# Attention with probabilities times values on two 64-column tiles of TensorE, one group of four heads on each

### What is the reference?

```python
sim  = einsum('bhqd,bhkd->bhqk', q, k) / sqrt(8)      # b=4, h=16, q=512, k=77, d=8
attn = softmax(where(mask, neg_inf, sim), axis=-1)
out  = einsum('bhqk,bhkd->bhqd', attn, v)             # probabilities times values
x    = x + tanh(g_xattn) * (out.reshape(4, 512, 128) @ W_O + b_O)
x    = x + tanh(g_ffn) * ffn(layernorm(x))            # 8 experts, 2 picked, and a shared one
```

### What was edited?

The five products of a half, each with 128 weight columns, become six with 64. Each has the values (32 columns) and the ones (32 columns) of one group of four heads, and writes one half of the accumulator's partitions: group 0 the partitions 0 to 63, group 1 those from 64 on. Chunk 2 has rows of both groups and is multiplied twice. The six stand one behind the other, with alternating groups, at the step at which the half's last product stood before. The chunks of a half are scored in the order 0, 3, 1, 4, 2, and `PROB` has seven slots and not four. The numerators of a half now lie in two pieces of 32 partitions, as do the denominators, so Ln and the multiplication into `AT` are two instructions each, and the last half's reciprocals are taken over all 128 partitions.

```diff
-PR = 4
+PR = 7
+ORDER = [0, 3, 1, 4, 2]
+UNITS = [(0, 0), (3, 1), (1, 0), (4, 1), (2, 0), (2, 1)]
...
-            def weigh(n):
-
-                b, i = n // CH, n % CH
-                half, c = i // NC, i % NC
-                rows = chunk_rows(c)
-                if c == 0 and 2 * b + half >= 2:
-                    pe.wait_ge(at_ready, 2 * b + half - 1)
-                if i == 0:
+            def weigh(m):
+
+                b, half = m // 2, m % 2
+                if m >= 2:
+                    pe.wait_ge(at_ready, 2 * (m - 1))
+                if half == 0:
                     pe.wait_ge(den_ready, b + 1)
-                    pe.wait_ge(drained, DRAIN[("vr", b, 0)] + 1)
-                if i == NC - 1:
                     pe.wait_ge(drained, DRAIN[("vr", b, 1)] + 1)
-                pe.wait_ge(exp_ready, n + 1)
-                last = pe.matmul(acc[(2 * b + half) % 2][:], VBD[0:rows, b % QB, c, half], PROB[0:rows, n % PR],
-                                 start=(c == 0), stop=(c == NC - 1))
-                last.then_inc(pv_done, 1)
+                pe.wait_ge(exp_ready, NC * m + NC)
+                for c, q in UNITS:
+                    rows, n = chunk_rows(c), NC * m + ORDER.index(c)
+                    pe.matmul(acc[m % 2][2 * GR * q:2 * GR * q + 2 * GR, :], VBD[0:rows, b % QB, c, 2 * half + q].rearrange("p t n -> p (t n)"),
+                              PROB[0:rows, n % PR], start=(c in (0, 3)), stop=(c == 2)).then_inc((pv_lo_done, pv_hi_done)[q], 1)
...
                 if LAG <= now < CHUNKS + LAG:
-                    weigh(now - LAG)
+                    if (now - LAG) % NC == NC - 1:
+                        weigh((now - LAG) // NC)
...
             def inverse(b, half):
...
-                act.activation(LD[num], acc[n % 2][den, :], ACT.Ln).then_inc(ln_ready, 1)
-                act.wait_ge(ln_ready, n + 1)
+                act.wait_ge(pv_lo_done, 3 * (n + 1))
+                act.activation(LD[2 * GR * half:2 * GR * half + GR], acc[n % 2][GR:2 * GR, :], ACT.Ln).then_inc(ln_ready, 1)
+                act.wait_ge(pv_hi_done, 3 * (n + 1))
+                act.activation(LD[2 * GR * half + GR:2 * GR * half + 2 * GR], acc[n % 2][3 * GR:, :], ACT.Ln).then_inc(ln_ready, 1)
...
             def normalise(b, half):
...
-                v.tensor_tensor(AT[num], acc[n % 2][num, :], RD[num], ALU.mult).then_inc(at_ready, 1)
+                for q in range(2):
+                    rows = slice(GR * (2 * half + q), GR * (2 * half + q + 1))
+                    v.tensor_tensor(AT[rows], acc[n % 2][2 * GR * q:2 * GR * q + GR, :], RD[rows], ALU.mult).then_inc(at_ready, 1)
...
             def last_normalise(part):
...
-                step(v.reciprocal(RD[num, toks], acc[n % 2][den, toks]))
+                step(v.reciprocal(RD[:, toks], acc[n % 2][:, toks]))
                 v.wait_ge(o_done, B - 1)
-                last = v.tensor_tensor(AT[num, toks], acc[n % 2][num, toks], RD[num, toks], ALU.mult)
...
+                for q in range(2):
+                    v.tensor_tensor(AT[GR * (2 + q):GR * (3 + q), toks], acc[n % 2][2 * GR * q:2 * GR * q + GR, toks],
+                                    RD[2 * GR * q + GR:2 * GR * q + 2 * GR, toks], ALU.mult).then_inc(at_ready, 1)
```

More of the change, by code:

```diff
@@ L75 @@
 MAXJ = [(0, 6), (6, 12), (12, 16)]
+ORDER = [0, 3, 1, 4, 2]
+UNITS = [(0, 0), (3, 1), (1, 0), (4, 1), (2, 0), (2, 1)]
+LO = [1, 1, 2, 2, 3]
+HI = [0, 1, 1, 2, 3]
 def chunk_rows(c):
@@ L157, in ffn_chunk, with hid_slot @@
     return b, (k - 1) % FC if b < B - 1 else k
+def hid_slot(n):
+    return (n % HR + NC) % PR
 def build(nc, x, ctx, mask, mask_t, g_att, g_ffn, w_q, b_q, b_qx, w_k, b_k, w_v, b_v, w_o, b_o,
@@ L193, in build @@
         VER = sb("VER", [P, NC, B])
-        BD = sb("BD", [P, NC, H // 2, DH])
+        BD = sb("BD", [P, NC, H, DH])
         MK = sb("MK", [KR, HG])
@@ L216, in build @@
         KX = sb("KX", [KR + MR, QB, G * GS], F32R)
-        VBD = sb("VBD", [P, QB, NC, 2, P])
+        VBD = sb("VBD", [P, QB, NC, 4, 2, GR])
         MX = sb("MX", [P, B, NT, H])
@@ L279, in build @@
         t1_done = sem("t1_done"); q_done = sem("q_done"); bo_done = sem("bo_done")
-        s_done = sem("s_done"); pv_done = sem("pv_done");
+        s_done = sem("s_done"); pv_lo_done = sem("pv_lo_done"); pv_hi_done = sem("pv_hi_done")
         o_done = sem("o_done"); t2_done = sem("t2_done"); lg_done = sem("lg_done");
@@ L389, in _ @@
             rstd(MV1, VE1, RS1, 1, rs1_ready)
-            step(pool.memset(BD[:], 1.0))
-            step(pool.affine_select(out=BD[:], in_=BD[:], compare_op=ALU.is_ge, fill=0.0, base=0,
+            one = BD[:, :, 0:H // 2]
+            step(pool.memset(one, 1.0))
+            step(pool.affine_select(out=one, in_=one, compare_op=ALU.is_ge, fill=0.0, base=0,
                                     pattern=[[P, NC], [-LK, H // 2], [0, DH]], channel_multiplier=1))
-            pool.affine_select(out=BD[:], in_=BD[:], compare_op=ALU.is_ge, fill=0.0, base=LK - 1,
-                               pattern=[[-P, NC], [LK, H // 2], [0, DH]], channel_multiplier=-1).then_inc(const_ready, 2)
+            step(pool.affine_select(out=one, in_=one, compare_op=ALU.is_ge, fill=0.0, base=LK - 1,
+                                    pattern=[[-P, NC], [LK, H // 2], [0, DH]], channel_multiplier=-1))
+            pool.tensor_copy(BD[:, :, H // 2:], one).then_inc(const_ready, 2)
             pool.dma_start(GATES[:, 0:1], on_all(g_att, P)).then_inc(d_gate, 16)
@@ L418, in denominators @@
                 if b >= QB:
-                    pool.wait_ge(pv_done, CH * (b - QB + 1))
-                pool.tensor_tensor(VBD[:, b % QB].rearrange("p c a (t n) -> p c (a t) n", t=2)[:, :, 1:3], BD[:].rearrange("p c h d -> p c (h d)").unsqueeze(2).to_broadcast([P, NC, 2, D // 2]),
-                                   VER[:, :, b:b + 1].unsqueeze(3).to_broadcast([P, NC, 2, D // 2]), ALU.mult).then_inc(den_ready, 1)
+                    pool.wait_ge(pv_lo_done, 6 * (b - QB + 1))
+                    pool.wait_ge(pv_hi_done, 6 * (b - QB + 1))
+                pool.tensor_tensor(VBD[:, b % QB, :, :, 1],
+                                   BD[:].rearrange("p c (q h) d -> p c q (h d)", q=4),
+                                   VER[:, :, b:b + 1].unsqueeze(3).to_broadcast([P, NC, 4, GR]), ALU.mult).then_inc(den_ready, 1)
             pool.wait_ge(d_ffn, 16 * 7)
@@ L518, in exp @@
             def exp(n):
-                rows = chunk_rows(n % NC)
+                rows = chunk_rows(ORDER[n % NC])
                 act.wait_ge(s_done, n + 1)
                 if n >= PR:
-                    act.wait_ge(pv_done, n - PR + 1)
+                    m, i = (n - PR) // NC, (n - PR) % NC
+                    if ORDER[i] <= 2:
+                        act.wait_ge(pv_lo_done, 3 * m + LO[i])
+                    if ORDER[i] >= 2:
+                        act.wait_ge(pv_hi_done, 3 * m + HI[i])
                 act.activation(PROB[0:rows, n % PR], sring[n % 2][0:rows, :], ACT.Exp, scale=DH ** -0.5).then_inc(exp_ready, 1)
@@ L527, in inverse @@
                 n = 2 * b + half
-                num, den = (slice(0, 64), slice(64, P)) if half == 0 else (slice(64, P), slice(0, 64))
-                act.wait_ge(pv_done, NC * (n + 1))
-                act.activation(LD[num], acc[n % 2][den, :], ACT.Ln).then_inc(ln_ready, 1)
-                act.wait_ge(ln_ready, n + 1)
+                act.wait_ge(pv_lo_done, 3 * (n + 1))
+                act.activation(LD[2 * GR * half:2 * GR * half + GR], acc[n % 2][GR:2 * GR, :], ACT.Ln).then_inc(ln_ready, 1)
+                act.wait_ge(pv_hi_done, 3 * (n + 1))
+                act.activation(LD[2 * GR * half + GR:2 * GR * half + 2 * GR], acc[n % 2][3 * GR:, :], ACT.Ln).then_inc(ln_ready, 1)
+                act.wait_ge(ln_ready, 2 * (n + 1))
                 if n >= 2:
-                    act.wait_ge(at_ready, n - 1)
-                act.activation(RD[num], LD[num], ACT.Exp, scale=-1.0).then_inc(rd_ready, 1)
+                    act.wait_ge(at_ready, 2 * (n - 1))
+                both = slice(2 * GR * half, 2 * GR * half + 2 * GR)
+                act.activation(RD[both], LD[both], ACT.Exp, scale=-1.0).then_inc(rd_ready, 1)
             def x2h(b):
@@ L665, in keys_vr @@
                 if i == 0 and b >= QB:
[L666 to L669, removed]
+                    v.wait_ge(pv_lo_done, 6 * (b - QB + 1))
+                    v.wait_ge(pv_hi_done, 6 * (b - QB + 1))
+                v.tensor_tensor(VBD[:, b % QB, first:last, :, 0],
+                                bank[:, 0:(last - first) * D].rearrange("p (c q n) -> p c q n", q=4, n=GR),
+                                BD[:, first:last].rearrange("p c (q h) d -> p c q (h d)", q=4),
                                 ALU.mult).then_inc(drained, 1)
@@ L705, in normalise @@
                 n = 2 * b + half
-                num = slice(0, 64) if half == 0 else slice(64, P)
                 v.wait_ge(rd_ready, n + 1)
@@ L709, in normalise @@
                     v.wait_ge(o_done, b)
```

(55 more changed lines are left out.)

### Where does the old version spend its time?

How to read it: one execution, slowest core, us unless ns; L and a number is a source line. 1 busy time by engine, 2 the same in 40 slices (tenths; PEclk the granted TensorE clock), 3 DMA queues, 4 the chain that set the end, 5 groups by cost and what they waited for, 6 DMA issues and landing times.

```text
span 171.6 us, 2310 instructions
## 1 busy us (share of the span) xinstructions
PE 145.7 (85%) x714; PEld 105.7 (62%) x714; DVE 131.0 (76%) x364; ACT 72.3 (42%) x122; POOL 41.3 (24%) x63
## 2 busy tenths in 40 slices
PE   0079975499998799959987899999989989999993
PEld 0055744386765467627654446668778968888893
DVE  4895999399697967974999558538999996985661
ACT  3124789712575253763525355781212122122120
POOL 7619871532009100320043031200002110200000
PEclk9999995559999999999999999999999999999999
DMA  4890214100044102430000200000000010010011
GB/s 110 239 215 2 32 46 107 31 0 4 15 107 100 24 4 54 101 90 2 0 2 0 59 6 0 0 0 0 4 2 0 0 61 4 0 61 2 0 65 61
DMA packets 9451, 6.90 MB, mean 40 GB/s; under 512 B 3979, under 2 KB 7359, under 8 KB 9439
## 3 DMA queue, kind: packets, MB, share of 16 engines
q1 hardware_dynamic: 8719, 6.48, 14.6%
q0 software_dynamic: 288, 0.14, 0.6%
q10 hardware_dynamic: 432, 0.13, 0.3%
HBM read 2.55 MB, written 1.05 MB: 21 GB/s over the span
## 4 chain that ended last, share of the span: by engine, by line
PE 52%; DVE 28%; ACT 9%; issue 6%; DMA 2%; POOL 2%; DVEq 0%; ACTq 0%
PE acc L1033 11%; PE dring L1072 6%; PE sring L1072 6%; DVE MX L675 5%; DVE XN L629 4%; PE sring L1016 4%; PE dring L1115 4%; PE acc L1115 3%; PE dring L998 2%; PE dring L986 2%; ACT KX L504 2%; DVE ST L612 2%; ACT KX L515 2%; DVE RD L718 2%; DVE AR L867 2%
## 5 line engine op out<-in xcount | busy, mean ns | idle before, releaser
L1033 PE MATMUL acc<-PROB,VBD 128*128 128x512 f32 (+1 forms) x80 | 41.4, 599 | 0.0
L1016 PE MATMUL sring<-QX,KX 128*128 128x512 f32 (+1 forms) x48 | 32.8, 712 | 3.1 <-ACT QX L564 2.2
L523 ACT ACTIVATE PROB<-sring 128x512 f32<-128x512 f32 (+1 forms) x40 | 23.5, 595 | 25.8 <-PE sring L1016 25.6
L675 DVE TENSOR_REDUCE MX<-dring 128x6 f32<-128x462 f32 (+1 forms) x48 | 25.7, 578 | 6.4 <-PE dring L998 6.1
L574 ACT ACTIVATE XNT<-sring 128x512 f32<-128x512 f32 x20 | 12.0, 600 | 37.8 <-PE sring L1072 37.8
L998 PEld LDWEIGHTS dring<-KX,QX 96*128 96x128 f32 x80 | 14.9, 218 | 10.3 <-DVE MX L675 4.5
L998 PE MATMUL dring<-KX,QX 96*128 96x308 f32 (+1 forms) x80 | 18.6, 343 | 2.4 <-DVE MX L675 1.2
L1016 PEld LDWEIGHTS sring<-QX,KX 128*128 128x128 f32 (+1 forms) x48 | 9.3, 197 | 15.2 <-issue 10.5
L453 POOL TENSOR_TENSOR EX<-EULER,DM 128x4 f32<-128x4 f32 x4 | 4.0, 1008 | 49.7 <-DVE DM L772 49.7
L867 DVE TENSOR_TENSOR AR<-XNT,acc 128x512 f32<-128x512 f32 x16 | 11.0, 685 | 5.0 <-PE acc L1090 4.8
L1033 PEld LDWEIGHTS acc<-PROB,VBD 128*128 128x128 f32 (+1 forms) x80 | 12.9, 191 | 2.1 <-issue 1.0
(11 more groups left out here) (166 smaller groups left out, 288.7 us busy)
## 6 DMA issues: line engine op xcount, KB each, us to landing
QX<-QH SPq DMA_DIRECT2D x24, 64.0 KB, 2.0
X<-in_x SPq DMA_DIRECT2D x4, 256.0 KB, 4.7
QX<-QL SPq DMA_DIRECT2D x12, 64.0 KB, 2.0
QX<-MT SPq DMA_DIRECT2D x12, 64.0 KB, 2.1
out<-XN SPq DMA_DIRECT2D x3, 256.0 KB, 2.0
WGU<-in_L_ffn_Wg SPq DMA_DIRECT2D x1, 256.0 KB, 5.8
WGU<-in_L_ffn_Wu SPq DMA_DIRECT2D x1, 256.0 KB, 5.9
WD<-in_L_ffn_Wd SPq DMA_DIRECT2D x1, 256.0 KB, 3.0
```

Source lines behind the costliest of these rows:

```text
L523: act.activation(PROB[0:rows, n % PR], sring[n % 2][0:rows, :], ACT.Exp, scale=DH ** -0.5).then_inc(exp_ready, 1)
L675: v.tensor_reduce(MX[:, b, n // 3, h0:h1], bank[:, 0:(h1 - h0) * LK].rearrange("p (h k) -> p h k", k=LK), AX.X, ALU.max).then_inc(drained, 1)
L1016: last = pe.matmul(sring[n % 2][0:rows, :], KX[:, b % QB, at:at + rows], QX[:, b % QB, g], start=(k == 0), stop=(k == len(parts) - 1))
L1033: last = pe.matmul(acc[(2 * b + half) % 2][:], VBD[0:rows, b % QB, c, half], PROB[0:rows, n % PR], start=(c == 0), stop=(c == NC - 1))
```

### How long did it take before?

| | before |
|---|---|
| median of 3 runs | 174.01 us (173.66 to 174.47) |
| the profiled execution | 173.65 us, span 171.6 us |
| TensorE busy | 145.7 us, 85% |
| VectorE busy | 131.0 us, 76% |
| ScalarE busy | 72.3 us, 42% |
| chain that ended last | TensorE 52%, VectorE 28%, ScalarE 9% |
| the product L1033 | 80 instructions (two for each of 40 products), 41.4 us busy, 11% of the chain |

### What happened to the run time?

Change in run time: +10.6%.

The changed kernel takes 192.16 us (median of 4 runs, 191.94 to 194.59) where the kernel before took 174.24 us beside it: a ratio of 1.106 (95% interval 1.097 to 1.116), 17.9 us more. The profiled execution took 192.3 us, its span is 190.5 us.

A forecast was written before the change was run, and what follows sets the result against it. TensorE was taken to bound attention at its beginning and end, with VectorE as close to the limit in the middle. Terms of -6 + 3.4 + about 0.5 made some 2 us less than 174: 171.8 us, between 167.5 and 178.0.

The forecast's parts named there:

- Tiles overlap, about 3.0 us for a half: A half's products in attention: six 64-column products overlap, about 3.0 us against 4.3, 10 us less for eight halves; likely, 3 in 4.
- Products in one go cost perhaps 0.5 us in the worst places: Behind each burst in attention: ScalarE lacks scores, with only two score banks; three exponentials of 0.59 us then hold TensorE.
- Each normalisation is 0.69 us longer, 2.7 us in all, and 0.7 us at the end: VectorE: seven normalisations one instruction longer, about four where VectorE is the limit, 2.7 us; the last's two pieces add 0.7 us.
- Six of the 10 us that the tiles save reach the end, where TensorE sets the pace: Attention before 65 us and from 98 us on: some 24 products where TensorE sets the pace, worth about 6 us.
- The other side, 181 us through tiles that take turns: Attention: tiles take turns, TensorE does 7 us more, 5.2 us bursts starve VectorE and ScalarE; slower by over 0.5%: 0.30.

### Why was the prediction wrong?

It forecast 171.8 us, between 167.5 and 178.0, and the kernel takes 192.2 where the one before takes 174.2. The main cause is where the products stand: the six of a half in one go at its last step, and not spread over its steps. With the same tiles and the same split instructions, but the six products in three pairs, the kernel took 183.8 us, so one go costs 8.5 of the 17.9 us; the old 128-column products put in one go, without tiles and without split instructions, cost 20.0 us. The second cause is what the layout of the accumulator costs the engines behind it: the split of Ln and of the normalisation, put alone on the kernel before, took 181.2 us, 7.2 us more.

These figures do not simply add up, since what one part costs depends on the others (one go: 20.0 us with the old products, 8.5 us with the tiles). In three pairs 9.4 us were left; the 2.2 us above the 7.2 belong to the tiles, the order of the chunks and the slots together, which were not taken apart, and there the tiles brought no gain that reached the end. In one go they seem to have brought one: 17.9 us lost with tiles and split instructions, 20.0 us with neither.

**Tiles overlap, about 3.0 us for a half.** Right. Six products took 2.73 us at the full clock. The Trainium skill (TensorEngine Tiling (Array Packing), Key Properties) says that different tiles can work in parallel; the trace agrees with these 2.73 us, where 128-column products took 4.3. The Trainium skill (the same page and section) says that a change of tiling mode drains TensorE, which the prediction left out. The trace agrees as far as it goes: a score product behind the tiles takes 0.43 to 0.45 us at the full clock, one behind a 128-column product 0.23. In one go that comes once in a half, in three pairs three times.

**Products in one go cost perhaps 0.5 us in the worst places.** This is the step that failed most: against the three pairs it was 8.5 us. It counted three exponentials behind a burst (a half's products in one go) and nothing else. Before, one product of 0.86 us stood at each step and gave TensorE work while ScalarE and VectorE worked on what it waited for next. In one go, the others get no scores and no maxima during the burst, and TensorE has too little to do behind it: from 102 to 107 us it was busy 1.28 us of 5. Ln on ScalarE, standing in front of the exponentials, was not the cause: set later for three halves, the kernel took 193.7 us.

**The clock has no term in the sum.** The prediction took the full clock of before for granted. Behind five stretches in which TensorE had little to do, the granted clock fell to half, for about 31 us in all between 45 and 136 us, and a half's products then took up to 4.01 us, nearly what they cost before. Filled with 59 products whose results nobody reads, the kernel got faster, 186.8 us, so the clock is part of the loss. How large a part is only bounded: TensorE's pieces of the chain at half clock come to 25 us in the changed kernel, 16 us in three pairs, 16 us with the old products in one go and 6.8 us with the split instructions alone. As an estimate, half of each at most goes through the clock: 12 of 17.9 us, 8 of 9.4, 8 of 20.0 and 3.4 of 7.2. So the waits cost time by themselves, at least some 12 of the 20.0 us where the old products stand in one go, and they bring on the low clock, which makes them dearer; in three pairs it may be most of what is left. Filling does not settle it there (186.6 us, 3.2 us more), since the added products themselves took 11.9 us of the chain.

**Each normalisation is 0.69 us longer, 2.7 us in all, and 0.7 us at the end.** Mis-sized. The second Ln, 0.59 us, was not in the sum at all. Both pieces lie one behind the other between the last product of a half and the projection, with TensorE waiting at the end of it, and the longer wait also brings the clock down. Seven halves with 0.59 + 0.69 us come to 9.0 us; measured alone the pieces cost 7.2 us, where 3.4 were predicted.

**Six of the 10 us that the tiles save reach the end, where TensorE sets the pace.** Not seen in the three pairs. TensorE's full busy time there was read as work that could be taken out. Part of it was work that stood in the time of a wait: in three pairs the products need some 3.6 us for a half and not 4.3, and yet the kernel is no faster than the old products with the split instructions alone (183.8 against 181.2 us).

**The other side, 181 us through tiles that take turns.** The side was right, the mechanism was not: the loss came with tiles that overlap.

### What carries over to other kernels?

What an engine does while others prepare its next input cost little here, and taking it out brought nothing in three pairs: before gathering small products into one go, list what the other engines get from that engine during the burst, and what is left for it to do behind the burst. Count the instructions behind the accumulator as well: a layout that cuts a tile's partitions in two doubles the time of each pass over it, on the path from product to product. When a change takes work from TensorE in a kernel bound by a chain of engines, look for gaps in its row and at the granted clock behind them.

### What did the runs show of the hardware?

Two fp32 products on 64-column tiles of the same 128 rows overlap almost wholly: their instructions start in pairs about 0.01 us apart, 12 of them take 2.73 us at the full clock and four 1.01 us, where two on all 128 columns took 0.86 us. The product behind them, with 128 columns, takes 0.2 us longer than one behind its like. It is the change that costs this and not the score product: where two added 128-column products stood between, they took 0.66 us (0.47 behind their like), and the score product behind them 0.23 us. The duration of a pass on VectorE and ScalarE did not change with 32 or 64 partitions (683 against 685 ns for the multiplication, 588 to 592 against 592 ns for Ln). In the changed kernel the granted clock fell to half five times between 45 and 136 us, once after 5 us in which TensorE was busy for 1.28 us; in the kernel before it stayed full from 44 us to the end of attention.
